# A grouped convolution set between the steps of four attentions, and its results copied by two engines in turn

**Profiler page.** How to read it: one execution, slowest core, us unless ns; L and a number is a source line. 1 busy time by engine, 2 the same in 40 slices (tenths; PEclk the granted TensorE clock), 3 DMA queues, 4 the chain that set the end, 5 groups by cost and what they waited for, 6 DMA issues and landing times.

```text
span 1690.4 us, 29064 instructions
## 1 busy us (share of the span) xinstructions
PE 1325.3 (78%) x7417; PEld 978.8 (58%) x7418; DVE 672.2 (40%) x1892; ACT 602.0 (36%) x1295; POOL 583.3 (35%) x632
## 2 busy tenths in 40 slices
PE   2777868698999999997775784618888889999943
PEld 2373646464444444466654573407877879999922
DVE  3354554634000001015554653543333334444465
ACT  3344444542000000035352442405454545666500
POOL 3222020000000000000167565666777776666600
PEclk9998999999999999998797876858999999999955
DMA  5891515045777777774541723634332333333288
GB/s 56 139 321 50 168 50 168 0 145 138 197 200 201 201 205 199 205 248 146 156 144 49 235 92 86 205 106 114 105 88 86 88 88 89 89 84 84 66 294 302
DMA packets 217005, 240.40 MB, mean 142 GB/s; under 512 B 55545, under 2 KB 193455, under 8 KB 215038
## 3 DMA queue, kind: packets, MB, share of 16 engines
q1 hardware_dynamic: 200062, 206.00, 43.4%
q0 software_dynamic: 16896, 33.86, 6.0%
HBM read 120.70 MB, written 107.94 MB: 135 GB/s over the span
## 4 chain that ended last, share of the span: by engine, by line
PE 50%; POOL 15%; issue 11%; DMA 10%; DVE 6%; ACT 4%; SPq 3%; DVEq 0%; POOLq 0%; ACTq 0%
PE ps L809 20%; POOL rows_dram L552 12%; PE ps L900 9%; PE ps L788 4%; PE ps L910 4%; POOL expert_out L572 2%; PE ps L699 2%; PE ps L730 2%; DMA arena<-expert_out 2%; DMA expert_out<-arena 2%; DMA rows_dram<-arena 2%; DMA arena<-in_x_dram 2%; ACT arena L648 2%; PE ps L714 2%; SPq L332 1%
## 5 line engine op out<-in xcount | busy, mean ns | idle before, releaser
L809 PE MATMUL ps<-arena 128*128 128x512 f32 x768 | 330.4, 592 | 1.2 <-DVE x L1157 1.2
L572 POOL DMA_INDIRECT expert_out<-arena x272 | 268.1, 986 | 113.6 <-issue 90.8
L552 POOL DMA_INDIRECT rows_dram<-arena x256 | 252.7, 987 | 85.2 <-issue 78.5
L900 PE MATMUL ps<-arena 128*128 128x128 f32 x2176 | 269.3, 278 | 0.0
L900 PEld LDWEIGHTS ps<-arena 128*128 128x128 f32 x2176 | 255.8, 193 | 1.4 <-issue 0.5
L809 PEld LDWEIGHTS ps<-arena 128*128 128x128 f32 x768 | 145.2, 189 | 186.4 <-issue 186.4
L547 POOL COPY arena<-arena 128x32 int32<-128x32 int32 x8 | 2.2, 279 | 632.8 <-DVE arena L1342 581.0
L1098 ACT COPY arena<-arena 128x512 f32 x272 | 168.2, 618 | 82.5 <-issue 54.9
L1428 DVE TENSOR_TENSOR arena<-arena,ps 128x512 f32<-128x512 f32 x136 | 93.6, 688 | 244.5 <-ACT arena L1093 235.1
L714 PE MATMUL ps<-arena 128*128 128x144 f32 x512 | 93.2, 312 | 94.3 <-DVE arena L1148 89.7
L714 PEld LDWEIGHTS ps<-arena 128*128 128x128 f32 x512 | 79.5, 205 | 130.2 <-DVE arena L1148 100.0
(11 more groups left out here) (160 smaller groups left out, 1657.8 us busy)
## 6 DMA issues: line engine op xcount, KB each, us to landing
conv_in<-arena SPq DMA_DIRECT2D x12, 2312.0 KB, 19.3
arena<-conv_in SPq DMA_DIRECT2D x48, 578.0 KB
conv_out<-arena SPq DMA_DIRECT2D x48, 512.0 KB, 7.0
arena<-conv_out SPq DMA_DIRECT2D x12, 2048.0 KB, 11.5
arena<-rows_dram SPq DMA_DIRECT2D x272, 65.0 KB, 1.8
arena<-expert_out SPq DMA_DIRECT2D x32, 512.0 KB, 5.6
arena<-windows SPq DMA_DIRECT2D x96, 128.0 KB
arena<-in_x_dram SPq DMA_DIRECT2D x4, 2048.0 KB, 8.3
```

Of the source, the lines that this page charges most:

```text
L552: nc.gpsimd.indirect_dma_start(rows_dram[:, :], bass.IndirectOffsetOnAxis(ap=slot[:, k, t:t + 1], axis=0), sendbuf[:, t], None).then_inc(s ...
L572: nc.gpsimd.indirect_dma_start(expert_out[:, :], bass.IndirectOffsetOnAxis(ap=xrow[:, u, k, C:C + 1].bitcast(I32), axis=0), yr[:, u % YRIN ...
L809: last = nc.tensor.matmul(ps[:, 2 * u + im, :], band[:, u, (2 * dx + dy) * PT * BW:(2 * dx + dy + 1) * PT * BW], grid[:, 2 * im:2 * im + 2 ...
L900: last = nc.tensor.matmul(ps[:, 2 * (u % 2) + n // 2, at_col:at_col + 128], w_up[:, u % 2, k, n * 128:(n + 1) * 128], xt[:, u % 2, k], sta ...
```

**Starting point.**

- median time, lowest, highest: 1693.45, 1688.06, 1695.22 us
- the profiled execution: time, span: 1692.2, 1690.4 us
- granted TensorE clock, mean: 0.905
- TensorE (PE) matmul busy: 1325.3 us, 78%
- VectorE (DVE), ScalarE (ACT), GpSimd (POOL) busy: 672.2, 602.0, 583.3 us
- chain that ended last: PE, POOL, issue, DMA, DVE, ACT: 50, 15, 11, 10, 6, 4%
- DMA moved, mean: 240.40 MB, 142 GB/s
- convolution's first product starts: 406.5 us
- second halves' first product (L699) in the chain: 739.7 us
- experts' first product starts: 1149.0 us

**Reference program.**

```python
qkv = _conv(_ln_c(x), w_qkv)                       # 1x1, 128 -> 384
agg = _conv(qkv, w_dw, 5x5, groups=384)            # depthwise
agg = _conv(agg, w_pw, groups=48)                  # 8 -> 8 in each group
ms = concatenate([qkv, agg], axis=1)               # 32 heads of q, k, v
q, k = relu(q), relu(k); v = [v, 1]
kv = einsum('bhnd,bhne->bhde', k, v)
out = einsum('bhnd,bhde->bhne', q, kv); out = out[:-1] / (out[-1:] + EPS)
x = x + (_conv(out, w_proj, 256 -> 128) * scale + beta)
t = tokens(x); n = _ln_t(t)
probs = softmax(n @ gate_w + gate_b); two best experts, renormalised
t = t + sum over the two of weight * (silu(n @ w1) * (n @ w2)) @ w3
```

**Patch.** The convolution is cut in two passes of 48 groups each: images 0 and 1, then images 2 and 3. A group of a pass is 4 products into one bank, and there are 96 of them; the bands are loaded once in each pass. The first pass's 48 groups are set into TensorE's stream between the steps of the first halves of images 2 and 3, the second pass's into the second halves of images 0 and 1, 24 groups in each of the four: one after every fourth qkv product, one after each batch of keys and values, and in each of the eight steps four single products; the second halves have three more groups ahead of the steps and two products at each of ten places after them. ScalarE copies the even groups out, VectorE the odd ones, from banks 0 and 1, each at fixed places of its own stream. The ring has three places. In these four halves other tiles share fewer PSUM banks (one for the projection, one for the layer norm's turned tiles, one for the second layer norm's, bank 3 for two uses). The loops over images of these halves are written out.

Rows for the experts are now normalised straight into one of two buffers (`tokrows`, by the image's parity), from which GpSimd scatters; `sendbuf`, its fill by DMA, the copy `xs` of the sum with its store into `x1`, and `rows_free` are gone. The second send of a row waits for a quarter of the first ones at a time. Images 0 to 2 have 64 sends each as before, and the experts and the images' way out are as they were.

```diff
+RING = 3
+GROUPS = 3 * HEADS
+STEP_OF_QKV = 4
+SGRP = 4
...
-        xs, t0 = region(t0, 1, TOK)
-        xs = xs[:, 0]
-        rowbuf, t0 = region(t0, NT, ROW)
-        sendbuf, t0 = region(t0, NT, ROW)
...
+        tokrows, at = region(0, 2 * NT, ROW)
+        tokrows = tokrows.rearrange("p (r t) w -> p r t w", r=2)
...
+        band, at = region(ring0, RING, 2 * 8 * BW)
+        patch, at = region(at, RING, 2 * OG)
+        sums, at = region(at, RING, 2 * AG)
...
+        def num_rows(half, b, m):
+
+            first = 2 if mixed(half, b) else 1
+            bank = (first, 2)[m % 2] if half == 0 and first == 1 else (first, 6)[m % 2]
+            return ps[:, bank, 0:2 * NW].rearrange("p (q w) -> p q w", q=2)
+
+        def proj_bank(half, b, n):
+
+            return 5 + n % 2 if half == 0 and not mixed(half, b) else 5
+
+        def ln_bank(c, n):
+
+            return 4 if isinstance(c, int) and c == B - 1 else 4 + 3 * (n % 2)
+
+        def ln_back_bank(c):
+
+            return 7 if isinstance(c, int) and c == B - 1 else 0
+
+        def x1_bank(b, n):
+
+            return 4 if mixed(1, b) else 2 + 2 * (n % 2)
+
+        def rows_bank(b):
+
+            return 3 if mixed(1, b) else 0
...
+            def load_group(g):
+                s, own, u = g // GROUPS, g % GROUPS, g % RING
...
+            def serve(first, past):
+
+                for g in range(first, past):
+                    s, own, u = g // GROUPS, g % GROUPS, g % RING
+                    sp.wait_ge(sm("conv_done"), g + 1)
+                    if g + RING < 2 * GROUPS:
+                        load_group(g + RING)
+                    sp.wait_ge(sm("aggr_dve" if g % 2 else "aggr_act"), g // 2 + 1)
+                    dst = conv_out[own * DIM:(own + 1) * DIM, :, 2 * s * AG:2 * (s + 1) * AG].rearrange("o s n -> s o n")
+                    sp.dma_start(dst, sums[:, u]).then_inc(sm(f"aggr_stored{u}"), 16)
+
+            def all_stored(past):
+
                 for u in range(RING):
-                    sp.wait_ge(sm("conv_done1"), it * RING + u + 1)
-                    load_group(it * RING + u + RING, u)
-                    store_group(it * RING + u, u)
-
-            sp.wait_ge(sm("x1_filled"), B * NPOS)
...
+            next_image(B // 2)
+            sp.wait_ge(sm("windows_stored"), 16)
+            sp.wait_ge(sm("conv_in_stored"), 16 * 3 * 3)
+            for g in range(RING):
+                load_group(g)
+            serve(0, 6)
+            store_conv_in(B // 2)
+            serve(6, 30)
+            store_conv_in(B - 1)
+            serve(30, 40)
+            sp.wait_ge(sm("kv_done0"), B * batches(0))
+            sp.wait_ge(sm("qr_ready"), B * NB)
+            sp.wait_ge(sm("conv_in_stored"), 16 * 3 * (B + 1))
+            all_stored(2 * HEADS)
             load_agg(0, (1, 2))
-            for u in range(RING):
...
+            serve(40, 50)
+            all_stored(GROUPS)
             load_agg(0, (0,))
-            with sp.Fori(0, B - 1) as b:
-                pause(sp, sm("kv_done1"), b * NB + NB)
-                load_agg(b + 1, (1, 2))
-                pause(sp, sm("num_done1"), b * UNITS + UNITS)
-                load_agg(b + 1, (0,))
-                keep(b)
-                send(b)
-            keep(B - 1)
-
-
+            serve(50, 56)
+            pause(sp, sm("kv_done1"), NB)
+            load_agg(1, (1, 2))
+            serve(56, 66)
+            pause(sp, sm("num_done1"), UNITS)
+            load_agg(1, (0,))
+            serve(66, 82)
+            pause(sp, sm("kv_done1"), 2 * NB)
+            all_stored(GROUPS + 2 * HEADS)
+            load_agg(2, (1, 2))
+            serve(82, 96)
+            pause(sp, sm("num_done1"), 2 * UNITS)
+            all_stored(2 * GROUPS)
+            load_agg(2, (0,))
+            pause(sp, sm("kv_done1"), 3 * NB)
+            load_agg(3, (1, 2))
+            pause(sp, sm("num_done1"), 3 * UNITS)
+            load_agg(3, (0,))
+
+            pause(sp, sm("kv_done1"), B * NB)
+            pause(sp, sm("num_done1"), B * UNITS)
...
-            with pool.Fori(0, B - 1) as b:
-                pause(pool, sm("rows_copied"), b * 16 + 16)
+            per = NT // SGRP
+
+            def set_meta(b, i):
+                tiles = slice(i * per, (i + 1) * per)
+                pause(pool, sm(f"scattered{b % 2}{i}"), (b // 2 * TOP + 1) * per * 16)
+                nc.gpsimd.tensor_copy(tokrows[:, b % 2, tiles, C].bitcast(I32), meta[:, b % 2, 1, 0, tiles].bitcast(I32))\
+                    .then_inc(sm("meta_set"), 1)
+                nc.gpsimd.tensor_copy(tokrows[:, b % 2, tiles, C + 1], meta[:, b % 2, 1, 1, tiles]).then_inc(sm("meta_set"), 1)
+                pause(pool, sm("meta_set"), (b * SGRP + i + 1) * 2)
+
+            def send(b, k, t):
+                if k and t % per == 0:
+                    set_meta(b, t // per)
+                nc.gpsimd.indirect_dma_start(rows_dram[:, :], bass.IndirectOffsetOnAxis(ap=slot[:, b % 2, k, t:t + 1], axis=0),
+                                             tokrows[:, b % 2, t], None).then_inc(sm(f"scattered{b % 2}{t // per}"), 16)
+
+            for b in range(B - 1):
                 pause(pool, sm("routed"), b + 1)
                 for k in range(TOP):
-                    set_meta(b, k)
                     for t in range(NT):
-                        send(k, t)
-                    sent(b, k)
-                pool.sem_inc(sm("rows_free"), 1)
+                        send(b, k, t)
...
+                if half and mixed(1, b) and n >= DEPTH - 1:
+                    pe.wait_ge(sm("tnt_ready"), b * NB + n - DEPTH + 2)
...
+                convolve(3, 0)
             pe.wait_ge(sm(f"bd_ready{half}"), 2 * b + 2)
             numerators(0)
             numerators(1)
             for n in range(NB):
+                convolve(0, 1)
                 if n + 1 < NB:
                     numerators(2 * n + 2)
+                convolve(0, 1)
                 if ahead is not None:
                     ln_turn(pe, ahead, n)
-                if along:
+                if along and not mixed(half, b):
                     along[0](n)
                 if n:
                     project(n - 1)
+                convolve(0, 1)
                 if n + 1 < NB:
                     numerators(2 * n + 3)
                 if ahead is not None and n:
                     ln_back(pe, ahead, n - 1)
                 if along:
                     along[1](n)
+                convolve(0, 1)
                 turn_back(n)
+                if along and mixed(half, b):
+                    along[0](n)
...
+            def convolve(groups, products):
+
+                for _ in range(4 * groups + products):
+                    g, t = divmod(made[0], 4)
+                    u = g % RING
+                    dy, dx = t // 2, t % 2
+                    made[0] += 1
+                    if t == 0:
+                        pe.wait_ge(sm(f"group_in{u}"), (g // RING + 1) * 16 * 3)
+
+                        if g >= 2:
+                            pe.wait_ge(sm("aggr_dve" if g % 2 else "aggr_act"), g // 2)
+                    grid = patch[:, u].rearrange("p (b y x) -> p b y x", b=2, y=GO)
+                    product = nc.tensor.matmul(ps[:, g % 2, :], band[:, u, (2 * dx + dy) * PT * BW:(2 * dx + dy + 1) * PT * BW],
+                                               grid[:, :, dy:dy + GA, dx:dx + GA], start=(t == 0), stop=(t == 3))
+                    if t == 3:
+                        product.then_inc(sm("conv_done"), 1)
...
-            with pe.Fori(0, GROUPS // RING) as it:
-                for u in range(RING):
-                    pe.wait_ge(sm(f"group_in{u}"), (it + 1) * 16 * 3)
-
-                    pe.wait_ge(sm("aggr_act"), it * RING + u + 1)
-                    pe.wait_ge(sm("aggr_dve"), it * RING + u + 1)
-                    grid = patch[:, u].rearrange("p (b y x) -> p b y x", b=B, y=GO)
-                    for im in range(2):
-                        for t in range(4):
-                            dy, dx = t // 2, t % 2
-                            last = nc.tensor.matmul(
-                                ps[:, 2 * u + im, :], band[:, u, (2 * dx + dy) * PT * BW:(2 * dx + dy + 1) * PT * BW],
-                                grid[:, 2 * im:2 * im + 2, dy:dy + GA, dx:dx + GA], start=(t == 0), stop=(t == 3))
-                        last.then_inc(sm(f"conv_done{im}"), 1)
...
+            first_half_pe(2, 3, convolve)
+            first_half_pe(3, None, convolve)
+            second_half_pe(0, None, convolve)
+            second_half_pe(1, 0, convolve)
+            assert made[0] == 2 * GROUPS * 4, made
+            pe.wait_ge(sm("aggr_act"), GROUPS)
+            pe.wait_ge(sm("aggr_dve"), GROUPS)
+            second_half_pe(2, 1, nothing)
+            second_half_pe(3, 2, nothing)
...
+            def evacuate(groups):
+
+                for _ in range(groups):
+                    g = at_group[0]
+                    at_group[0] += 1
+                    if g % 2 == 0:
```

(82 more changed lines are left out.)

349 lines of the change are left out of this document (156 added, 193 removed).

**Outcome.** The edit cost 1.7% of the run time.

The change made the kernel slower: 1719.97 us (median of 4, 1714.57 to 1724.02) against 1690.76 us (median of 4), a ratio of 1.0171 with a 95% interval of 1.0128 to 1.0213. The forecast was 1635 us.

A forecast was written before the change was run, and what follows sets the result against it. TensorE was taken as the limit: busy throughout the convolution, held by step-to-step waits in the attention halves. 1693 - 34 (idle filled) - 25 (scatter waits) = 1634 us; predicted 1635 us, range 1598 to 1672.

The forecast's parts named there:

- That the stage of 330 us would go off the path and fill idle time: Convolution products put into four attention halves holding 94 us of TensorE idle; 94 - 60 = 34 us won.
- 40 us for waits that remain: In the four mixed halves, 40 us of TensorE idle stay unfilled, as it still waits on division and copies.
- The term for transfers, 20 us: In the four mixed halves, 20 us left for the three-deep ring waiting behind large DRAM stores and aggregate loads.
- the strongest way to slower: Each of 96 convolution groups waits 1 us more for loads or copy, costing 96 us; near 1730 us, slower 0.06.
- Fewer banks: In the four mixed halves, fewer banks were one reason products can't fill all the idle; no size of its own.
- The scatter and the double row buffer, 25 us: Second halves of images 2 and 3 and experts' start: long waits go, scatter itself stays, about 25 us won.
- What stayed, stayed: Experts and output, after the attention halves, were forecast to stay as they are.

**Why the prediction was wrong.**

**The outcome and its cause.** The kernel became 1.7% slower (1720 us against 1691 us, where 1635 us was forecast) because the stretch into which the convolution was mixed took 712 us, 69 us more than the separate work before (643 us). TensorE was busy for 584 us of it, and for 581 us before, so what was added is idle time and not slower products; the granted clock of the whole was 0.917, and 0.905 before. The main cause is that the groups' small loads stand in one queue behind large transfers, while TensorE, which takes its stream in order, stands at their products: the three stores of 2312 KB for one image blocked the queue for 23 us, with a ring that holds about 21 us of work. With these stores cut into pieces of 578 KB that alternate with the groups' transfers, and nothing else altered, the kernel took 18.8 us less; in a kernel with this cut and with the copies in a better order, cutting the loads of the aggregate too won a further 25.4 us. The second cause, of 21.5 us, is the order of the copies in ScalarE's and VectorE's streams. Whether the stores would have done no harm on a queue of their own wasn't tried. With all three mended the kernel took 1651.4 us, 2.6% less than before.

**That the stage of 330 us would go off the path and fill idle time: the step that failed.** The forecast counted 94 us of TensorE idle in the four halves, took off 40 us for waits that remain and 20 us for transfers, and kept 34 us as won. Measured, nothing was won and 69 us were lost. The count itself was too high, as the kernel before shows when it is cut where its halves begin (first halves of images 2 and 3, the convolution, second halves of images 0 and 1):

```profile
core 0: us, PE busy (x) PEld busy (x) DVE busy (x) ACT busy (x) POOL busy (x), PEclk, DMA share, GB/s
246.36:337.77 91.41, 70.79 (x373) 48.95 (x373) 47.38 (x160) 42.34 (x118) 8.57 (x13) 0.95 0.27 78
337.77:406.53 68.76, 60.63 (x309) 40.82 (x309) 31.93 (x64) 26.86 (x62) 0.00 (x0) 0.97 0.51 150
406.53:737.76 331.23, 330.40 (x769) 145.15 (x769) 33.21 (x48) 28.66 (x48) 0.00 (x0) 1.00 0.72 201
737.76:807.84 70.08, 58.89 (x368) 49.19 (x369) 29.12 (x122) 34.96 (x88) 0.00 (x0) 0.86 0.57 176
807.84:889.70 81.86, 60.30 (x373) 50.37 (x374) 48.85 (x163) 37.95 (x91) 35.19 (x40) 0.85 0.45 142
```

The first halves held 20.6 and 8.1 us of idle, near the 33 us counted. The second halves of images 0 and 1 held 11.2 and 21.6 us, where 61 us were counted: they took 152 us together and not 175 us, and TensorE was busy for 78% of them and not 65%. The 65% had been read between 860 and 960 us, most of which lies in the half of image 2, where the products wait for the scatter. That makes 61.5 us instead of 94 us, and with the 60 us taken off nothing is left to win. It fits that even the kernel with all three costs mended has 68.5 us of idle in the stretch, where 62.3 us had been before.

Nor is the idle spread like the products. In the qkv products TensorE had hardly any: six groups made the stretch of image 2 20.2 us longer, for 20.6 us of products. In the keys and values of the two first halves (17.3 and 17.5 us before, ten groups each, 34.4 us of products) there was almost none either, and they became 63.4 and 60.2 us longer. Of the four stretches of eight steps only that of image 2 filled idle time: it grew by 15.5 us for 27.5 us of products.

**The term for transfers, 20 us.** The forecast had the ring of three wait behind the large stores and the loads of the aggregate. The mechanism was right and mis-sized, with no row behind the 20 us: cutting the large transfers won 44 to 47 us. What it has to be sized by is the time for which the queue is blocked in one go, 23 us here, against the 21 us that the ring holds.

**The copies' order.** It stood in the forecast only inside the strongest way to slower, 1 us more for each of the 96 groups, waiting for its loads or its copy, and a time near 1730 us; slower had a chance of 6 in 100. The wait was named at the wrong product: not the group's own copy was late, but the one behind it. In the keys and values ScalarE and VectorE waited for a group's last product before copying the next batch, which was ready, and TensorE then waited up to 1.8 us for that copy, 40.0 us at 25 places. With the copy set ahead of the group's copy out these waits vanished and 21.5 us were won. The page "Perfetto Trace Analysis" of the Trainium skill (Per-engine timelines, Tensor Engine Instruction) says that ScalarE's and VectorE's queues are strictly first in, first out; the trace agrees, with values that had been turned before a group of 3.45 us began and were copied 0.6 us after its end.

**Fewer banks.** The forecast named them and gave them no figure of their own. In the kernel before, with the sharing of the second halves alone, images 0 and 1 took 29 us longer (though the whole kernel took only 10.5 us longer, since less was then waited for the scatter). With all of the change's sharing and the convolution as a stage of its own the two halves took 81.4 and 100.6 us, 30 us more than before. With their 165.2 us of products that would be 347.2 us; mixed, and with the three costs mended, they took 324.6 us. So the products fill 22.6 us of waits there, but these are waits that the sharing makes, and against the kernel before with its own banks (152 us and the products, 317.1 us) the mix stays 7.5 us behind. What a mix without sharing would give wasn't tried; the banks are all in use.

**The scatter and the double row buffer, 25 us.** Right in kind and undersized: between the second half of image 1 and the experts' first product the kernel took 49 us less (210.5 against 259.3 us). The second halves of images 2 and 3 fell from 99.0 and 98.7 us to 85.6 and 83.6 us, 28.4 us together; TensorE's waits for the division in them, in which the wait for the scatter before publishing shows, fell from 56.6 to 26.8 us. From there to the experts it took 41.3 us instead of 61.7 us: TensorE's wait for the first rows fell from 24.6 to 6.4 us, as GpSimd's last send before the experts came 30.5 us after the last half and not 45.5 us. The gain doesn't hang on the mixing: with the convolution as one stage the same part took 211.2 us.

**What stayed, stayed.** The experts and the output took 541 us in both.

**What to carry to other kernels.**

Before filling a stage's idle time with another stage's products, cut it into stretches and look which of them has any: here the densest stretches got 32 of the first pass's 48 groups, and only in the loose steps of one image was time filled. Count the idle in the very stretches that the products go to: here 100 us read in a neighbouring stretch had suggested twice as much. Whatever feeds such products has to be looked at as one queue in order: the longest single transfer ahead of a small load, against the work that the ring holds, decided here, and cutting large transfers into pieces between the small ones won 44 us without moving a byte less. In the engines that copy results out, set each copy that unblocks the main stream ahead of the one that must wait for products still running.

**What the runs showed of the hardware.**

Issuing is not a fixed cost. Two loads of a group were issued in 1.1 us with little ahead of them, and in 9.84 us behind three stores of 2312 KB, which themselves took 12.97 us; a store of 578 KB took 0.52 us. So SyncE stands while it issues when what is queued ahead is large. It was no wait for a semaphore: the products that the load had to wait for had ended at 299.7 us, and the issue ran from 307.94 to 317.78 us. The Trainium skill ("DMA: Bandwidth & Descriptors", Anatomy of one DMA, told there for GpSimd's path) says that a semaphore wait happens on the issuing sequencer before dispatch and that the DMA engines just consume their queues. In this trace SyncE's wait for products does stand between its issues (from 329.66 to 333.29 us); no run here shows what the DMA engines wait for.

A group of 545 KB in three loads needed 8.3 us to land in the stage by itself, at a DMA share of 0.60 and 188 GB/s. The stage of the kernel before ran at a share of 0.72 and 201 GB/s, so it was the round of a ring of three, and not full DMA engines, that set 4.49 us for each group.

With fewer banks the same products of two second halves kept TensorE busy for 131.8 us instead of 119.2 us; its waits between them had grown, and the granted clock of the halves was 0.82 and 0.74 where it had been 0.86 and 0.85.
